# u*B of 28 of 64 state tiles as a product of turned u and a diagonal matrix of B on TensorE

## The diff under test

The set of 14 tiles is replaced by 28 odd tiles (MADE) whose u*B TensorE computes by itself: a chunk of 128 steps of u, turned (steps on the partitions), times a 128x128 diagonal matrix with B of those steps on its diagonal, which gives channels x steps in PSUM, 8 chunks a tile. For 16 of the tiles GpSimd makes the 8 diagonals in one affine select over 128x1024, for 12 ScalarE makes them by 8 copies of the identity scaled by B. To this end u is turned by TensorE once for each quarter of the tiles and copied out by ScalarE (`turn_u`, `copy_turned_u`), and B twice an iteration (`turn_b`, `copy_turned_b`). The loads of row B by DMA and GpSimd's products u*B go; the exp of every tile goes to the tile itself. The memory for it comes from the buffers of v, from raw_dbc, which is laid into yt, and from one plane that the two buffers each of delta1 and u1 now share.

```diff
-    SHARED = (7, 11, 15, 19, 23, 27, 31, 35, 39, 43, 47, 55, 59, 63)
-    B_AHEAD, V_AHEAD = 5, 5
+    MADE_BY_ACT = (1, 5, 9, 13, 17, 29, 41, 45, 49, 53, 57, 61)
+    MADE_BY_POOL = tuple(range(3, TILES, 4))
+    MADE = tuple(sorted(MADE_BY_ACT + MADE_BY_POOL))
+    A_AHEAD, V_AHEAD = 1, 5
+    SEED_V = 2
...
+    TURN_B_AT = (38, 4)
+    TURN_U_AT = (54, 5, 27, 42)
+    W_AT, RAW_AT = 55, -6
...
-        v_sb = [sb(f"v{i}", [P, T]) for i in range(NV)]
-        assert len(SHARED) % NV == 0
+        dg_act = sb("dg_act", [P, T])
+        dg_pool = sb("dg_pool", [P, T])
+        ut = [sb(f"ut{i}", [P, T]) for i in range(2)]
+        bt0 = sb("bt0", [P, T // P, NS // 2])
+        bt1 = [sb(f"bt1_{s}", [P, T // P, NS // 2]) for s in range(2)]
+
+        def bt_of(d, s):
+            return bt1[s] if d else bt0
...
-                    if k + B_AHEAD in SHARED:
-                        load_b(it, k + B_AHEAD, s)
...
-            def times_b(it, k, s):
-                c, d = k // HALF_TILES, QUARTER_DIR[k // NS]
-                if k == SHARED[0]:
-                    pool.wait_ge(u_ready, it * 2 + 1)
-                if k == next(t for t in SHARED if t >= NS):
-                    pool.wait_ge(u_ready, it * 2 + 2)
-                i = SHARED.index(k)
-                v = v_sb[i % NV][:]
-                pool.wait_ge(vb_loaded[i % NV], it * (16 * len(SHARED) // NV) + 16 * (i // NV + 1))
-                nc.gpsimd.tensor_tensor(v, u_of(d, s)[:, c, :], v, ALU.mult).then_inc(vp_ready, 1)
+            def before_diagonals(it, k):
+                pool.wait_ge(bt_out, it * DIRS + (2 - QUARTER_DIR[k // NS]))
+                pool.wait_ge(v_made, last_use(MADE_BY_POOL, it, k))
+
+            def diagonals(it, k, s):
+                d, n = QUARTER_DIR[k // NS], k % NS
+                nc.gpsimd.affine_select(out=dg_pool[:].rearrange("p (q t) -> p q t", q=CHUNKS),
+                                        in_=bt_of(d, s)[:, :, n // 2:n // 2 + 1].to_broadcast([P, CHUNKS, P]),
+                                        compare_op=ALU.is_equal, fill=0.0, base=0, pattern=[[0, CHUNKS], [-1, P]],
+                                        channel_multiplier=1).then_inc(diag_by_pool, 1)
...
-                if k in SHARED:
-                    act.wait_ge(h_ready, tiles(it, k - 1))
-                    to = bv[k % 2]
-                else:
-                    act.wait_ge(summed, tiles(it, k + 1 - gap(k)))
-                    to = tile_of(k)
-                nc.scalar.activation(to[:], delta_of(d, s)[:, c, :], ACT.Exp,
+                act.wait_ge(summed, tiles(it, k + 1 - gap(k)))
+                nc.scalar.activation(tile_of(k)[:], delta_of(d, s, c), ACT.Exp,
                                      scale=a_step[s][:, c, n:n + 1]).then_inc(da_ready, 1)
 
-            def both_signs(e, h, i, j, to, bias, done):
-                nc.scalar.activation(scratch[j][:, e, half(h)], bank[i % 2][:], ACT.Abs, bias=bias).then_inc(abs_done, 1)
-                nc.scalar.activation(to[:, e, half(h)], bank[i % 2][:], ACT.Relu, bias=bias).then_inc(done, 1)
+            def diagonals(it, k, s):
+
+                d, n = QUARTER_DIR[k // NS], k % NS
+                act.wait_ge(bt_out, it * DIRS + (2 - d))
+                act.wait_ge(v_made, last_use(MADE_BY_ACT, it, k))
+                for q in range(CHUNKS):
+                    made_one = nc.scalar.activation(dg_act[:, chunk(q)], ident[:], ACT.Copy,
+                                                    scale=bt_of(d, s)[:, q, n // 2:n // 2 + 1])
+                made_one.then_inc(diag_by_act, 1)
+
+            def copy_turned_u(it, quarter):
+                act.wait_ge(u_turned, turns(it, quarter))
+                nc.scalar.copy(ut[quarter % 2][:], banks[:]).then_inc(ut_out, 1)
+
+            def copy_turned_b(it, d, s):
+                act.wait_ge(b_turned, it * DIRS + (2 - d))
+                nc.scalar.copy(bt_of(d, s)[:],
+                               bank[0][:, 0:CHUNKS * NS // 2].rearrange("p (q n) -> p q n", q=CHUNKS)
+                               ).then_inc(bt_out, 1)
...
+                    if k + A_AHEAD in MADE_BY_ACT:
+                        diagonals(it, k + A_AHEAD, s)
+                    if k - AHEAD == TURN_B_AT[1]:
+                        copy_turned_b(it, 0, s)
+                    if k - AHEAD in TURN_U_AT[1:]:
+                        copy_turned_u(it, TURN_U_AT.index(k - AHEAD))
...
+            def make_v(it, k, s):
+                if k == next(t for t in MADE if t // NS == k // NS):
+                    pe.wait_ge(ut_out, turns(it, k // NS))
+                if k in MADE_BY_ACT:
+                    pe.wait_ge(diag_by_act, count_of(MADE_BY_ACT, it, k + 1))
+                    diag = dg_act
+                else:
+                    pe.wait_ge(diag_by_pool, count_of(MADE_BY_POOL, it, k + 1))
+                    diag = dg_pool
+
+                pe.wait_ge(h_ready, tiles(it, k - 1))
+                for q in range(CHUNKS):
+                    mm = pe.matmul(bv[k % 2][:, chunk(q)], ut[k // NS % 2][:, chunk(q)], diag[:, chunk(q)],
+                                   start=True, stop=True)
+                mm.then_inc(v_made, 1)
+
+            def turn_u(it, quarter, s):
+                d = QUARTER_DIR[quarter]
+                pe.wait_ge(u_ready, it * 2 + (2 - d))
+                for q in range(CHUNKS):
+                    mm = pe.transpose(banks[:, chunk(q)], u_of(d, s, quarter // 2)[:, chunk(q)], ident[:])
+                mm.then_inc(u_turned, 1)
+
+            def turn_b(it, d):
+                for q in range(CHUNKS):
+                    mm = pe.matmul(bank[0][:, q * NS // 2:(q + 1) * NS // 2], dbc[:, chunk(q)], ident[:, 1:NS:2],
+                                   start=True, stop=True)
+                mm.then_inc(b_turned, 1)
...
-                    if (k + 2) % TILES in SHARED:
-                        pass
-                    elif k + 2 < TILES:
-                        rep_b(it, k + 2, s)
+                    to_bv = make_v if (k + 2) % TILES in MADE else rep_b
+                    if k + 2 < TILES:
+                        to_bv(it, k + 2, s)
                     elif more:
-                        rep_b(it + 1, k + 2 - TILES, 1 - s)
+                        to_bv(it + 1, k + 2 - TILES, 1 - s)
...
+                    if k == TURN_B_AT[1]:
+                        pe.wait_ge(ut_out, turns(it, 0))
+                        if more:
+                            pe.wait_ge(logvar, (it + 1) * NH + 1)
+                        turn_b(it, 0)
+                    if k == TURN_U_AT[1]:
+                        pe.wait_ge(bt_out, it * DIRS + 2)
+                        if more:
+                            pe.wait_ge(logvar, (it + 1) * NH + NH)
+                        turn_u(it, 1, s)
+                    if k == TURN_U_AT[2]:
+                        if not early(it, 1):
+                            pe.wait_ge(gated, it * DT)
+                        if more:
+                            pe.wait_ge(conv_out, (it + 1) * (2 * FILLS) + 2 * FILLS)
+                        turn_u(it, 2, s)
+                    if k == TURN_U_AT[3]:
+                        pe.wait_ge(gated, it * DT + 1)
+                        turn_u(it, 3, s)
...
-                nc.vector.tensor_tensor(bv[k % 2][:], u_of(d, s)[:, c, :], bv[k % 2][:],
+                nc.vector.tensor_tensor(bv[k % 2][:], u_of(d, s, c), bv[k % 2][:],
                                         ALU.mult).then_inc(v_ready, 1)
 
             def scan(it, k):
                 d = QUARTER_DIR[k // NS]
                 dve.wait_ge(da_ready, tiles(it, k + 1))
                 h = tile_of(k)[:]
-                if k in SHARED:
-                    dve.wait_ge(summed, tiles(it, k + 1 - gap(k)))
-                    dve.wait_ge(vp_ready, others(it, k + 1))
-                    a, b = bv[k % 2][:], v_sb[SHARED.index(k) % NV][:]
+                if k in MADE:
+                    dve.wait_ge(v_made, made(it, k + 1))
                 else:
                     dve.wait_ge(v_ready, own(it, k + 1))
-                    a, b = h, bv[k % 2][:]
+                a, b = h, bv[k % 2][:]
...
-                    if k + 1 not in SHARED:
+                    if k + 1 not in MADE:
                         times_b(it, k + 1, s)
...
```

More of the change, by code:

```diff
@@ L33, in conv_seq_kernel @@
     assert DT == 2 and NH == 2 and BC == 32 and RANK == 32 and NB % 2 == 0
-    NB_TILE, NC, NV = 11, 4, 2
+    NB_TILE, NC = 11, 4
     SEED = 11
-    SHARED = (7, 11, 15, 19, 23, 27, 31, 35, 39, 43, 47, 55, 59, 63)
-    B_AHEAD, V_AHEAD = 5, 5
+    MADE_BY_ACT = (1, 5, 9, 13, 17, 29, 41, 45, 49, 53, 57, 61)
[3 more added lines that the diff above has]
+    SEED_V = 2
     LAG, HELD = 5, 6
@@ L104, in conv_seq_kernel @@
         parts0 = sb("parts0", [P, T], BF16)
-        delta1 = [sb(f"delta1_{s}", [P, DT, T]) for s in range(2)]
-        u1 = [sb(f"u1_{s}", [P, DT, T]) for s in range(2)]
+        delta1 = sb("delta1", [P, DT + 1, T])
+        u1 = sb("u1", [P, DT + 1, T])
```

(132 more changed lines are left out.)

1 line of the change is left out of this document (removed).

## What the kernel has to compute

```python
dbc = einsum('bld,ed->ble', x, dbc_w)              # x: (8, 1024, 256)
delta, Bm, Cm = split(dbc, [32, 48])               # rank 32, 16 states
delta = softplus(einsum('blr,dr->bld', delta, dtp_w) + dtp_b)
dA  = exp(delta[..., None] * A)
dBu = delta[..., None] * Bm[:, :, None, :] * x[..., None]
def step(h, (dA_t, dBu_t, C_t)):
    h = dA_t * h + dBu_t
    return h, einsum('bdn,bn->bd', h, C_t)
# y = scan(step) + x * Dp, once forward and once on the reversed sequence
# out = y_forward * silu(xp) + y_backward * silu(xp) + skip
```

## Baseline

| | before |
|---|---|
| time, median of 3 runs | 19956.15 us |
| time of the profiled execution | 19934.59 us |
| its span | 19932.9 us |
| span of one of the 96 iterations | 207.6 us (19932.9 / 96) |
| VectorE busy | 19455.5 us, 98% |
| GpSimd busy | 19157.3 us, 96% |
| TensorE busy | 14528.1 us, 73% |
| ScalarE busy | 11945.0 us, 60% |
| mean granted TensorE clock | 0.916 of full speed |
| DMA, mean | 231 GB/s |

### One profiled run, no edit

How to read it: one execution, slowest core, us unless ns; L and a number is a source line. 1 busy time by engine, 2 the same in 40 slices (tenths; PEclk the granted TensorE clock), 3 DMA queues, 4 the chain that set the end, 5 groups by cost and what they waited for, 6 DMA issues and landing times.

```text
span 19932.9 us, 254164 instructions
## 1 busy us (share of the span) xinstructions
PE 14528.1 (73%) x76704; PEld 9891.2 (50%) x76704; DVE 19455.5 (98%) x11328; ACT 11945.0 (60%) x12793; POOL 19157.3 (96%) x8468
## 2 busy tenths in 40 slices
PE   7777777777777777777777777777777777777776
PEld 4454544445554454554545444445545454455454
DVE  7999999999999999999999999999999999999999
ACT  6565655656556565665656656565565656656564
POOL 7999999999999999999999999999999999999999
PEclk8999999999899899999999999999998999999998
DMA  6777777777777777777777777777777777777776
GB/s 213 229 235 228 232 233 228 234 229 236 227 230 236 225 235 233 226 235 230 236 228 234 233 225 236 228 233 232 228 236 224 235 234 228 234 229 235 230 235 215
DMA packets 1241817, 4594.63 MB, mean 231 GB/s; under 512 B 164480, under 2 KB 175232, under 8 KB 1191040
## 3 DMA queue, kind: packets, MB, share of 16 engines
q1 hardware_dynamic: 1106560, 4035.41, 59.3%
q0 software_dynamic: 82944, 503.35, 12.6%
q10 hardware_dynamic: 50688, 36.88, 0.7%
HBM read 4046.61 MB, written 134.22 MB: 210 GB/s over the span
## 4 chain that ended last, share of the span: by engine, by line
issue 46%; DVE 31%; PE 15%; ACT 5%; DVEq 1%; POOL 1%; ACTq 1%; DMA 0%; POOLq 0%
DVE tile L934 17%; DVE bv L918 11%; PE y L756 6%; PE bank L789 5%; PE bv L746 4%; ACT tile L562 2%; DVE w L949 1%; ACT pre L570 1%; ACT bv L562 1%; POOL tile L394 1%; ACT xf L567 1%; DVE z L941 1%; DVE yt L941 1%; PE bank L777 0%; DVEq L917 0%
## 5 line engine op out<-in xcount | busy, mean ns | idle before, releaser
L394 POOL TENSOR_TENSOR tile<-tile,c 128x1024 f32<-128x1024 f32 x6144 | 14669.4, 2486 | 670.1 <-DVE tile L934 572.4
L934 DVE TENSOR_TENSOR_SCAN tile<-tile,bv 128x1024 f32<-128x1024 f32 x4800 | 10775.0, 2275 | 138.7
L756 PEld LDWEIGHTS y<-ident,tile 128*128 128x128 f32 x49152 | 6530.2, 156 | 1125.5 <-issue 359.5
L756 PE MATMUL y<-ident,tile 128*128 128x128 f32 x49152 | 7068.6, 298 | 5.6 <-POOL tile L394 5.6
L746 PE MATMUL bv<-parts,select 128*128 128x512 bf16 x9600 | 3320.4, 432 | 5107.4 <-DVE tile L934 5092.9
L918 DVE TENSOR_TENSOR bv<-u,bv 128x1024 f32<-128x1024 f32 x4800 | 5720.0, 1214 | 118.9 <-PE bv L746 102.9
L562 ACT ACTIVATE tile<-delta,a_step 128x1024 f32<-128x1024 f32 x4800 | 5339.6, 1141 | 129.9 <-PE y L756 115.9
L746 PEld LDWEIGHTS bv<-parts,select 128*128 128x128 bf16 x9600 | 687.2, 104 | 7045.1 <-DVE tile L934 6808.2
L562 ACT ACTIVATE bv<-delta,a_step 128x1024 f32<-128x1024 f32 x1344 | 1504.4, 1119 | 3526.9 <-DVE tile L934 3354.2
L406 POOL TENSOR_TENSOR v<-u,v 128x1024 f32<-128x1024 f32 x1344 | 3347.3, 2491 | 0.0
L934 DVE TENSOR_TENSOR_SCAN tile<-bv,v 128x1024 f32<-128x1024 f32 x1344 | 3044.2, 2265 | 108.9 <-ACT bv L562 104.7
(11 more groups left out here) (74 smaller groups left out, 10264.3 us busy)
## 6 DMA issues: line engine op xcount, KB each, us to landing
c<-c_rows SPq DMA_DIRECT2D x6144, 512.0 KB, 4.7
v<-c_rows SPq DMA_DIRECT2D x1344, 512.0 KB, 5.9
w<-pre POOLq DMA_DIRECT2D x96, 1024.0 KB, 11.0
xf<-tmp POOLq DMA_DIRECT2D x96, 1024.0 KB, 11.8
delta<-pre POOLq DMA_DIRECT2D x96, 1024.0 KB, 10.7
delta<-tmp POOLq DMA_DIRECT2D x96, 1024.0 KB, 10.8
pre<-out_dram SPq DMA_DIRECT2D x88, 1024.0 KB, 6.8
out_dram<-z POOLq DMA_DIRECT2D x96, 512.0 KB, 9.1
```

Source lines behind the costliest of these rows:

```text
L394: nc.gpsimd.tensor_tensor(tile_of(k)[:], tile_of(k)[:], c_sb[k % NC][:], ALU.mult).then_inc(p_ready, 1)
L756: mm = pe.matmul(y[:, chunk(q)], tile_of(k)[:, chunk(q)], ident[:], is_transpose=True, start=(k % HALF_TILES == 0 and q % (CHUNKS // NH) = ...
L934: nc.vector.tensor_tensor_scan(h, a, b, 0.0, ALU.mult, ALU.add).then_inc(h_ready, 1)
```

## On the chip

New time over old: 1.0094, so slower.

The changed kernel takes 20147.08 us (median of 4 runs, 20128.1 to 20151.53) against 19955.24 us before; the ratio is 1.0094, with a 95% interval of 1.0081 to 1.0107. The forecast was 18,750 us.

The account below looks back on a forecast made before the run. VectorE was taken to bound the kernel, GpSimd right behind: 186 us of VectorE work, 4.9 us of earlier gaps and about 4.5 us of new waits for TensorE make 195.4 us an iteration, 18,750 us in all, range 18,250 to 19,500.

Parts of the forecast that it names:

- What VectorE loses: VectorE's products u*B: 14 of 50 an iteration go, at 1.19 us each, so 16.7 us, from 202.7 to 186.0 us busy.
- GpSimd: GpSimd loses 14 products of 2.49 us (34.9 us), gains 16 affine selects (19 us), from 199.6 to 184 us an iteration.
- The affine select over 128x1024: GpSimd's select over 1024 columns takes 1.2 us, at most 2.3, estimated from 0.29 us over 128 columns.
- ScalarE: ScalarE gains 96 small copies (33 us) and about 5 us of copies out, 162 us an iteration, off the path.
- TensorE: TensorE's busy time an iteration goes from 151 to 200 us by earlier busy times, taken as 180 to 185 at full clock.
- its new products: TensorE's 28 x 8 diagonal products take about 1.9 us a tile, 53 us an iteration in all.
- the rival in which it would keep a clock near 0.9 and become the bound: TensorE's 200 us bound the kernel, buffer waits add 4%: 208.5 us an iteration, 20,020 us; slower was given 0.10.
- The waits: VectorE's gaps an iteration: 4.9 us as before plus about 4.5 us of new waits for TensorE.
- The place: Beside the conv products, TensorE already busy 12.54 of 13 us, and wherever preparation delays a bv fill, VectorE will now wait.

## Looking back

### Why the prediction was wrong

The forecast was 18,750 us, 6% faster; the kernel took 20147.08 us, 0.9% slower than before. The main cause: TensorE's new products stand in its program order beside the matmuls that prepare the next iteration. In one such stretch TensorE is busy 12.95 of 13 us; it fills the two PSUM buffers too late, and VectorE waits. VectorE's idle time grew by 1493.0 us while its work fell by only 1276.0 us. With 7 of the 8 chunk products left out in all 28 tiles the kernel took 19033.72 us; with them left out only in 7 crowded tiles (made in slots with two preparation fills, or where VectorE's waits sat), 19514.56 us; in 7 quiet tiles away from such pairs, 20241.06 us.

Step by step:

- **What VectorE loses** was put at 16.7 us an iteration, to 186.0 us busy. Its products fell by (5720.0 - 4193.9) / 96 = 15.9 us, close to that, but busy time only by 13.3 us, to 189.4. Its instructions overlap a little at their ends, and a part of that overlap is lost where gaps stand between them: their durations added up exceed its busy time by 791 us before and by 466 us after. A miss of 3.4 us an iteration, 325 us in all.
- **GpSimd** was put at 184 us and came to 184.9. The affine select over 128x1024, estimated at 1.2 us from one of 128 columns that took 0.29 us, took 1.146 us. The exchange of a 2.49 us product for it was as good as forecast.
- **ScalarE** was put at 162 us and "off the path". The 155.7 us are fine, the path is not: with one scaled copy of eight for its 12 tiles the kernel took 19710.85 us, and the span was 440.3 us shorter. A mean load of 74% said nothing on whether a diagonal, eight copies of 2.4 us together, is there when TensorE's program comes to it: TensorE stood 372.6 us for them. This part overlaps with that of the products and is not to be added to it.
- **TensorE** was put at 180 to 185 us at the full clock and came to 188.7, at a granted clock of 0.981; its new products, put at 53 us, were busy for (3111.6 + 2456.2) / 96 = 58.0 us. That was nearly right, and the rival in which it would keep a clock near 0.9 and become the bound did not come true, though its time (20,020 us) was close.
- **The waits** are the step that failed: "about 4.5 us of new waits for TensorE", 9.4 us of gaps in all, were given without a row behind the number. It came to 1970.4 / 96 = 20.5 us. The miss of 11.1 us an iteration, 1068 us in all, and the 325 us above make up all but 4 of the 1397 us between the forecast and the time. The place was named rightly: before the change TensorE was already busy 12.54 of 13 us beside the conv products. But the sum then took TensorE's work by its mean. A tile's new product takes 2.05 us. Six of the 28 stand in slots with two preparation fills of 3.6 us together, and with one more they are the seven crowded tiles above. Room that TensorE has in other tiles cannot be used for them, as a `bv` buffer can be filled only after the scan that frees it.

What the runs do not settle: which slots would be the right ones. Spreading the paired fills over two slots did not help (20381.12 us; and 20160.94 us when done to the kernel before, against 19946.42 us), so it is the load of the stretch that counts, and not that two fills stand together; why the spread cost time even there was not settled. A placement that turns the 28 products into a gain was not looked for. Nor is it settled how much of ScalarE's part is the wait for its diagonals, and how much its later evictions.

### What to carry to other kernels

When work is moved from a full engine to one with room on the mean, fold both engines' busy time over one iteration and add the new work to each stretch by itself: a queue in program order with two buffers between the engines cannot carry room from one stretch to another. Here 73% busy on the mean hid a stretch of 96%, and the bound engine gave back in waits more than it saved in work. To find whether placement or amount is the trouble, take the same work off in two different places; here the two kernels differ by 726.5 us (20241.06 against 19514.56). Then look at what else moved: in the slower one it was ScalarE's work that came late.

### What the hardware showed beyond that

- Less work for TensorE made the kernel slower. With 49 of an iteration's 224 chunk products left out in seven quiet tiles it took 20241.06 us; the granted clock fell from 0.981 to 0.962, and the time at 1.2 GHz rose from 769 to 1521 us. That the clock is the cause is not shown: with as many left out in seven crowded tiles the time at 1.2 GHz rose too, to 1194 us, and the kernel took 19514.56 us. What grew in the slower kernel is VectorE's waits for ScalarE's exps, by 118.2 us (139.8 to 258.0), while those for TensorE's fills fell by 63.6. Of the loss of 90.3 us of span some 66 us lie in tiles 14 to 25, nearly all in 13 iterations in which that stretch took about 5 us longer. In each of them ScalarE starts an exp near tile 15 late, after idle time that the profile puts down to no instruction; all such time before exps is 208.7 us in the changed kernel and 253.4 us in this one. Two iterations of the slower kernel, each over tiles 14 to 25, without and with such a gap of 6.06 us (length, then PE, PEld, DVE, ACT, POOL busy us, then the clock):

```profile
788.48:829.62 41.14, 40.19 (x239) 28.88 (x241) 36.21 (x21) 27.31 (x39) 31.55 (x16) 1.00 0.53 173
993.40:1039.84 46.44, 41.92 (x239) 30.39 (x241) 36.32 (x20) 28.38 (x40) 31.55 (x16) 0.96 0.47 154
```

  The exp with its gap, the product that waits for ScalarE's diagonal, and the clock shortly before the gap, in the pause and after it:

```profile
998.39 2.19 ACT L606 ACTIVATE tile<-delta,a_step 128x1024 f32<-128x1024 f32 x2 [6.06 <-issue]
999.66 2.29 DVE L1071 TENSOR_TENSOR_SCAN tile<-tile,bv 128x1024 f32<-128x1024 f32 x1 [3.98 <-ACT tile L606]
1003.04 3.53 PE L840 MATMUL bv<-dg_act,ut 128*128 128x128 f32 x16 [3.56 <-ACT dg_act L615]
```

```profile
975.00:979.00 4.00, 4.00 (x23) 3.74 (x22) 3.77 (x3) 2.73 (x4) 4.00 (x3) 0.57 0.39 131
999.00:1002.00 3.00, 0.48 (x5) 0.24 (x3) 2.33 (x2) 3.00 (x8) 0.49 (x1) 1.00 0.76 281
1003.00:1006.00 3.00, 2.96 (x14) 2.96 (x15) 2.36 (x2) 3.00 (x6) 1.78 (x2) 0.50 0.19 67
```

  TensorE stood at a granted clock of 1.00, and the clock was at its lower level when it started again: in this stretch the low clock followed the pause. It had also been low some 15 us before the gap. Why ScalarE's gap is longer in this kernel, and whether the earlier low clock has a part in it, stays open. The Trainium skill (TensorE: Matmul & The Clock Gate, "Part 1: The HAM clock gate") says that the slow clock is the default state and that activity releases it; the traces agree in direction: 0.916 before with TensorE 73% busy, 0.981 after with 90%.
- An affine select of GpSimd that spreads one element over 128 columns and keeps the diagonal took 1.146 us for 128x1024 float32, less than half of the 2.413 us of its product over the same shape, which has two inputs.
